# The relative-position bias of the score maxima taken from the fp32 bias tile by products, in an eight-core transformer kernel

### Which function is being tuned?

```python
# x (8, 512, 256), ctx_1024 (8, 64, 256), float32; 16 heads of 16
x = x + _L0_xattn_ref(_layernorm(x), ctx_1024, wq, wk, wv, wo, rel_bias)   # the change acts here
x = x + _L0_ffn_ref(_layernorm(x), router_w, router_b, expert_w, expert_b) # top-1 of 8 experts
x = x + _L1_xattn_ref(_layernorm(x), ctx_1024, ctx_1024, ...)
x = x + _L1_ffn_ref(_layernorm(x), fast_b, w_fc, w_proj, u, v, gate)

# in _L0_xattn_ref: T = 512 tokens, S = 64 keys
bias = transpose(rel_bias[bucket(s - t)], (2, 0, 1))[None]   # 32 buckets, 16 heads; a function of s - t
scores = einsum('bhtd,bhsd->bhts', q, k) + bias
weights = softmax(scores, axis=-1)
```

### Which lines change?

The DMA program stores the lines once, in fp32 and head by head (16 rows of 896 bytes), and reads back only bst, now with the token innermost (512 pieces of 640 bytes in each half of the partitions). The bf16 lines and bmax are gone, with their copy on VectorE and a memset on GpSimd. In the m pieces of c = 1 the one bf16 product with bmax becomes four fp32 products, one for each head pair r: bst is the stationary operand, 128 or 32 tokens wide, the identity is the moving one, and the output is strided in PSUM. In sb/1 four products of 320 columns become eight of 160. The product of the lines is turned: the heads are now its output partitions. The orders of the engines stay as they are but for the pieces that are gone (bm on the DMA queue, bl on VectorE).

```diff
-        lines32, lines16 = sb("lines32", [JL, 2, 2, NP]), sb("lines16", [JL, 2, H], BF16)
-        bmax = sb("bmax", [P, 2, S, H], BF16)
-        bst = sb("bst", [P, TB, NP])
+        bst = sb("bst", [P, NP, TB])
...
+        lines32 = flat(dg[0:H])[:, 0:NL]
...
-        ld32 = nc.dram_tensor("bias_lines32", (2, NL, NP), F32, kind="Internal").ap()
-        ld16 = nc.dram_tensor("bias_lines16", (NL, H), BF16, kind="Internal").ap()
+        ld32 = nc.dram_tensor("bias_lines32", (H, NL), F32, kind="Internal").ap()
...
             def line_store(c):
-                sp.wait_ge(lines16_ready, 1)
-                sp.dma_start(ld16.rearrange("(a p) h -> p a h", p=JL), lines16[:]).then_inc(lines_stored, 16)
-                sp.wait_ge(lines32_ready, 2)
+                sp.wait_ge(lines32_ready, 1)
+                sp.dma_start(ld32, lines32).then_inc(lines_stored, 16)
+
+            def bias_tokens(c):
+
+                sp.wait_ge(lines_stored, 16)
                 for half in range(2):
-                    sp.dma_start(ld32[half].rearrange("(a p) n -> p a n", p=JL), lines32[:, :, half]).then_inc(lines_stored, 16)
-
-            def bias_keys(c):
-
-                sp.wait_ge(lines_stored, 48)
-                sp.wait_ge(zeroed, 1)
-                for tile, rows in enumerate((P, TB - P)):
-                    src = bass.AP(ld16.tensor, tile * P * H, [[H, rows], [1, S * H]])
-                    sp.dma_start(bmax[0:rows, tile].rearrange("p s h -> p (s h)"), src).then_inc(bmax_loaded, 16)
-
-            def bias_tokens(c):
-
-                sp.wait_ge(lines_stored, 48)
-                for half in range(2):
-                    src = bass.AP(ld32.tensor, half * NL * NP, [[NP, S], [1, TB * NP]])
-                    sp.dma_start(bst[half * S:(half + 1) * S].rearrange("p t n -> p (t n)"), src).then_inc(bst_loaded, 16)
+                    src = bass.AP(ld32.tensor, half * NL, [[1, S], [2 * NL, NP], [1, TB]])
+                    sp.dma_start(bst[half * S:(half + 1) * S], src).then_inc(bst_loaded, 16)
...
             def bias_lines(c):
...
-                for a in range(2):
-                    last = pe.matmul(psum("bl", c)[0:JL, a * H:(a + 1) * H], c_s["onehot"][0:NB, a * JL:(a + 1) * JL], rel_s[:],
-                                     start=True, stop=True)
+                last = pe.matmul(psum("bl", c)[0:H, 0:NL], rel_s[:], c_s["onehot"][0:NB, 0:NL], start=True, stop=True)
...
             def max_scores(l, k):
...
-                    terms = [(q16[l][:, m, i * P:(i + 1) * P], kbh[l][:, m])]
+                    last = pe.matmul(psum(name, c)[:], q16[l][:, m, i * P:(i + 1) * P], kbh[l][:, m],
+                                     start=True, stop=True)
                     if biased(l, c):
-                        pe.wait_ge(identb_ready, 1)
-                        pe.wait_ge(bmax_loaded, 32)
-                        terms.append((identb[:], bmax[:, i, :, m * 2 * PJ:(m + 1) * 2 * PJ]))
-                    products(psum(name, c)[:], terms).then_inc(filled(name, c)[0], 1)
+                        pe.wait_ge(bst_loaded, 32)
+                        rows = min(P, TB - i * P)
+                        own = psum(name, c)[0:rows].rearrange("p (s r h) -> p r h s", r=PJ, h=2)
+                        for r in range(PJ):
+                            last = pe.matmul(own[:, r], bst[:, m * PJ + r, i * P:i * P + rows],
+                                             ident.rearrange("p (h s) -> p h s", h=2), start=False, stop=True,
+                                             skip_group_check=True)
+                    last.then_inc(filled(name, c)[0], 1)
...
             def score_bias(c):
                 pe.wait_ge(bst_loaded, 32)
-                for r in range(PJ):
-                    own = psum("s0", c, r).rearrange("p (m w) -> p w m", m=KT)[:, 0:TB]
-                    pe.matmul(own, ident, bst[:, :, r * KT:(r + 1) * KT],
+                for m in range(KT):
+                    for r in range(PJ):
+                        pe.matmul(psum("s0", c, r)[:, m * W:m * W + TB], ident, bst[:, m * PJ + r],
                                   start=False, stop=False, skip_group_check=True)
```

More of the change, by code:

```diff
@@ L110 @@
     "sp": """
-        xa/0 xb/0 lk0/0 xb/1 lc/0 xa/1 lo/0 lq0/0 ls/0 le0/0 bs/0 le1/0 bm/0 bt/0 lr/0 lv0/0 lf/0 lk1/0 lb/0 lv1/0
-        lp/0 tw/0 tf/0 tg/0 tx/0 tu/0 ya/0 yb/0 ya/1 yb/1
+        xa/0 xb/0 lk0/0 xb/1 lc/0 xa/1 lo/0 lq0/0 ls/0 le0/0 bs/0 le1/0 bt/0 lr/0 lv0/0 lf/0 lk1/0 lb/0 lv1/0 lp/0
+        tw/0 tf/0 tg/0 tx/0 tu/0 ya/0 yb/0 ya/1 yb/1
     """,
@@ L123 @@
     "dve": """
[L124 to L130, removed]
+        n0t/0 n0s/0 n0a/0 n0t/1 n0b/0 n0s/1 n0a/1 n0c/0 n0b/1 n0c/1 ka0/0 sa/0 q0/0 k0/0 m03/0 m01/0 m00/0 m02/0 q0/1
+        a0/0 m00/1 m01/1 g0/0 a1/0 m02/1 f0/0 m03/1 we0/0 d0/0 va0/0 sf/0 we1/0 we2/0 r0/0 we3/0 ob0/0 oa0/0 n1a/0
+        d0/1 n1b/0 n1c/0 g1/0 r0/1 ka1/0 x1/0 ob0/1 va1/0 g/0 oa0/1 oh/0 n1a/1 n1b/1 n1c/1 st/0 x1/1 xm/0 xn/0 gs/0
+        g/1 oh/1 b/0 ea0/0 xm/1 eb0/0 xn/1 eb1/0 gs/1 ea1/0 eb2/0 ea2/0 n2t/0 n2s/0 b/1 eb0/1 n2a/0 ea0/1 n2b/0 n2c/0
+        ea2/1 n2s/1 eb2/1 n2t/1 n2a/1 n2b/1 m13/0 m12/0 m11/0 m10/0 n2c/1 f1/0 m13/1 m10/1 d1/0 m11/1 m12/1 r1/0
+        ob1/0 oa1/0 n3a/0 sr/0 n3b/0 n3c/0 d1/1 x3/0 r1/1 ob1/1 oa1/1 n3a/1 l/0 n3b/1 n3c/1 c0/0 x3/1 c1/0 c3/0 l/1
+        c2/0 c0/1 c2/1 c1/1 c3/1 ya/0 yb/0 ya/1 yb/1
     """,
@@ L360, in xattn_ffn @@
             for k in ("kraw_ready", "kbs_ready", "vb_ready", "q32_ready", "q16_ready", "rdx_ready"))
-        lines32_ready, lines16_ready, lines_stored, bmax_loaded, bst_loaded = (
-            sem(n) for n in ("lines32_ready", "lines16_ready", "lines_stored", "bmax_loaded", "bst_loaded"))
+        lines32_ready, lines_stored, bst_loaded = (sem(n) for n in ("lines32_ready", "lines_stored", "bst_loaded"))
         identb_ready = sem("identb_ready")
@@ L461, in _ @@
                 lp=load(ld_wp, (wp_s[:], wp)), lf=load(ld_fc, (wfc_s[:], wfc)), ls=load(ld_side, (u_s[:], u), (vfb_s[:], vfb)),
-                bm=bias_keys, bt=bias_tokens, tf=ternary_in(0), tg=ternary_in(1), tw=ternary_out(0), tx=ternary_out(1),
+                bt=bias_tokens, tf=ternary_in(0), tg=ternary_in(1), tw=ternary_out(0), tx=ternary_out(1),
                 tu=side_out, ya=store(0), yb=store(1)))
@@ L470, in _ @@
             pool.memset(neghalf[:], -0.5)
-            pool.memset(bmax[:, 1], 0.0).then_inc(zeroed, 1)
             for l in range(2):
@@ L556, in line_copy @@
                 act.wait_ge(*filled("bl", c))
-                for a in range(2):
-                    act.activation(lines32[:, a].rearrange("p h (r m) -> p h r m", m=KT),
-                                   psum("bl", c)[0:JL, a * H:(a + 1) * H].rearrange("p (m r h) -> p h r m", m=KT, h=2),
-                                   ACT.Copy).then_inc(lines32_ready, 1)
+                act.activation(lines32, psum("bl", c)[0:H, 0:NL], ACT.Copy).then_inc(lines32_ready, 1)
+                act.wait_ge(lines32_ready, 1)
+                act.sem_inc(freed[HOMES["bl", c][0]], 1)
             def high_x(n):
@@ L736, in tables @@
                 dve.tensor_copy(identb[:], ident).then_inc(identb_ready, 1)
[L738 to L743, removed]
             def keys(l):
@@ L764, in piece @@
                     dve.wait_ge(*filled(f"va{l}", c))
-                    dve.wait_ge(zeroed, 2)
+                    dve.wait_ge(zeroed, 1)
                     if l == 1:
@@ L1055, in _ @@
             run("dve", dict(
-                k0=tables, bl=line_copy, **scales(G_MOE, moe_maxima, moe_after), **scales(G_FFN, lambda: None, ffn_after),
+                k0=tables, **scales(G_MOE, moe_maxima, moe_after), **scales(G_FFN, lambda: None, ffn_after),
                 ka0=keys(0), ka1=keys(1), va0=values(0), va1=values(1), q0=queries, **{f"m{l}{k}": maxima(l, k) for l in range(2) for k in range(I * KT)},
```

### What does the profiler show before the change?

How to read it: one execution, slowest core, us unless ns; L and a number is a source line. 1 busy time by engine, 2 the same in 40 slices (tenths; PEclk the granted TensorE clock), 3 DMA queues, 4 the chain that set the end, 5 groups by cost and what they waited for, 6 DMA issues and landing times.

```text
span 117.9 us, 2196 instructions; the slowest of 8 cores (115.9 to 117.9 us)
## 1 busy us (share of the span) xinstructions
PE 101.1 (86%) x741; PEld 64.5 (55%) x741; DVE 83.1 (70%) x219; ACT 62.3 (53%) x124; POOL 22.8 (19%) x51
## 2 busy tenths in 40 slices
PE   0396999886988899999999999799895898999980
PEld 0354774453545585554444456464573487878850
DVE  0244436768999798688989986954746457999881
ACT  4000559276993372598991025496571513999700
POOL 8722520000000220200003702029602002000050
PEclk9999999999999999999999999999999999999999
DMA  3899997999950000007044000131300000000004
GB/s 56 209 203 288 327 206 83 264 303 356 340 227 0 0 6 0 0 3 95 0 89 92 0 0 0 34 63 23 66 0 0 6 0 0 0 0 6 0 28 152
DMA packets 9551, 10.39 MB, mean 88 GB/s; under 512 B 6492, under 2 KB 7972, under 8 KB 9028
## 3 DMA queue, kind: packets, MB, share of 16 engines
q1 hardware_dynamic: 9444, 10.22, 33.7%
q10 hardware_dynamic: 96, 0.03, 0.1%
HBM read 8.39 MB, written 0.55 MB: 76 GB/s over the span
## 4 chain that ended last, share of the span: by engine, by line
PE 50%; DVE 29%; DMA 6%; issue 5%; ACT 4%; SPq 2%; POOL 1%; DVEq 0%; POOLq 0%
PE ps L1081 15%; PE ps L1343 6%; PE ps L1351 6%; PE ps L1344 6%; DMA x<-x 6%; DVE rl L1040 5%; DVE ew_s L1036 4%; DVE mx L884 4%; PE ps L1138 3%; DVE x L909 2%; DVE st L912 2%; DVE sfc L1000 2%; PE ps L1201 2%; ACT rdx L653 2%; PE ps L1315 2%
## 5 line engine op out<-in xcount | busy, mean ns | idle before, releaser
L487 POOL TENSOR_TENSOR rstd<-ve,neghalf 128x2 f32<-128x2 f32 x8 | 5.6, 698 | 51.9 <-DVE ve L854 51.9
L884 DVE TENSOR_REDUCE mx<-ps 128x8 bf16<-128x512 f32 x16 | 10.2, 679 | 4.4 <-PE ps L1081 4.4
L604 ACT ACTIVATE prob<-ps 128x512 f32<-128x512 f32 x16 | 8.3, 606 | 2.8 <-PE ps L1221 2.8
L566 ACT ACTIVATE xT<-ps 128x512 f32<-128x512 f32 x4 | 2.4, 598 | 13.5 <-PE ps L1138 13.4
L1343 PE MATMUL ps<-ewh,rh 128*128 128x512 f16 x24 | 9.1, 379 | 0.0
L1344 PE MATMUL ps<-ewl,rh 128*128 128x512 f16 x24 | 9.1, 379 | 0.0
L861 DVE TENSOR_SCALAR xn<-x,mv,rstd 128x256 f32<-128x256 f32 x16 | 6.0, 409 | 3.8 <-POOL rstd L487 3.8
L843 DVE BATCH_NORM_STATS2 st<-x 128x6 f32<-128x256 f32 x8 | 3.2, 422 | 7.9 <-DMA x<-x 7.6
L704 ACT ACTIVATE prob<-ps,cs 128x256 f32<-128x256 f32 x16 | 6.6, 467 | 4.0 <-PE ps L1406 4.0
L1138 PE MATMUL ps<-con_s,xn 128*128 128x128 f32 x32 | 6.1, 320 | 2.7 <-DVE xn L861 1.6
L1081 PE MATMUL ps<-wvo_s,att 128*128 128x256 f32 x32 | 7.8, 388 | 0.6 <-DVE att L898 0.6
(11 more groups left out here) (191 smaller groups left out, 245.2 us busy)
## 6 DMA issues: line engine op xcount, KB each, us to landing
ew_s<-ew SPq DMA_DIRECT2D x2, 1024.0 KB, 8.8
wvo_s<-wvo SPq DMA_DIRECT2D x2, 512.0 KB, 9.7
wfc_s<-wfc SPq DMA_DIRECT2D x1, 1024.0 KB, 11.8
wp_s<-wp SPq DMA_DIRECT2D x1, 1024.0 KB, 14.1
bst<-bias_lines SPq DMA_DIRECT2D x2, 320.0 KB, 6.6
x<-x SPq DMA_DIRECT2D x4, 128.0 KB, 4.2
wkq_s<-wkq SPq DMA_DIRECT2D x1, 512.0 KB, 12.4
out<-x SPq DMA_DIRECT2D x4, 128.0 KB, 1.8
```

The lines of the kernel that those rows point to most:

```text
L604: act.activation(prob[l][:].rearrange("p (m r) t -> p m r t", m=KT)[:, :, r, cols(c)], psum(f"s{l}", c, r)[:].rearrange("p (m t) -> p m t" ...
L884: dve.tensor_reduce(dst, src, X, ALU.max).then_inc(emptied(f"m{l}{k}", c)[0], 1)
```

### What were the times without the change?

| what | value |
|---|---|
| time, median of 3 runs | 120.91 us (119.67 to 121.17) |
| the profiled execution: its own time, and the span of its slowest core | 119.7 us, 117.9 us |
| granted TensorE clock, all cores | 0.997 to 1.000 |
| busy: PE, VectorE, ScalarE, GpSimd | 86%, 70%, 53%, 19% |
| chain that ended last: PE, VectorE, DMA, issue, ScalarE | 50%, 29%, 6%, 5%, 4% |
| the four products of m00/1 and m01/1 start at | 22.55, 22.77, 22.98 and 23.20 us; g0/0 at 23.41 us |
| DMA of the lines: stores issued, read-back of bmax issued | 6.5 to 7.9 us, 15.2 and 15.6 us |

### Did it help?

Change in run time: +4.7%.

The change made the kernel slower: 125.69 us (124.84 to 126.78, 7 runs) against 120.51 us (119.67 to 121.80, 7 runs), ratio 1.047, 95% interval 1.042 to 1.053. That is 5.2 us, and lies above the range of the prediction. Ratios here leave out executions that count as disturbed (one die over 1% slower than the other at a lower clock, or the time over 1.5% above the fastest), the profiled one after the change among them; the medians of all seven divide to 1.043.

A forecast was written before the change was run, and what follows sets the result against it. PE's order was taken to set the pace from 22 to 36 us, VectorE right behind. Products added 3.0 us, 0.49 us absorbed, leaving about 2.5: 120.9 + 2.5 = 123.4 us; predicted 123.3 us, 8 in 10 between 121.4 and 125.0.

The forecast's parts named there:

- The price of the products: Four m pieces of c = 1: eight fp32 instructions, 0.96 us, replace a 0.21 us bf16 product; +0.75 us each, +3.0 us in all.
- the gap ahead of the scores: PE's wait for ScalarE ahead of the scores of c = 1: absorbs only 0.49 us of the added product time.
- The 1.10 us ahead of the transposed maxima: PE's gap there: no slack, since VectorE waited 1.15 us for f0/0, issued after the same scores, so it shifts too.
- The hope that the narrow products of 32 tokens would be faster: Rival for the m pieces: under 0.12 us an instruction, later waits swallow a microsecond, ending about 121.3 us; no own chance.
- The DMA part is off the path: Read-back of bst: landed about 23.4 us, wanted at 22.8 us, expected some 2 us earlier, near 21 us; no cost added.
- The 22.8 us: Time at which bst is now wanted by the bias products of the m pieces of c = 1.
- If bst landed late, it would be nearer 125 us: Rival on the bst read-back: a late landing puts the kernel nearer 125 us; no chance of its own given.

### Why was the prediction wrong?

The prediction was 123.3 us, 121.4 to 125.0, from one term: sixteen fp32 products on the path of TensorE (PE) for 2.5 us. The kernel took 125.69 us, 5.2 us more than before. The direction was right; the size was half of what came, because a second term, PE's wait for the bias tile bst, was set to zero.

**The main cause.** The products that add the bias to the maxima now read bst, and bst lands too late for them. It landed at 21.0 to 24.5 us, mean 23.2, while PE came to the first piece that needs it at 19.7 to 22.2 us and was ready to use it 0.2 us later. PE waited 0.8 to 3.7 us on seven of eight cores, and on four of them its clock then fell to half, which cost another 1.6 to 2.5 us. With the same products reading a tile of zeros that waits for no transfer, the kernel took 121.34 us, 1.5% above before; the changed kernel itself, on the same chip, 124.56 us, 4.0% above. So about three fifths of the loss is the wait and the clock, two fifths the products.

**The price of the products: right on the path, with two small errors that cancel.** It was put at 0.96 us for the eight fp32 instructions of a piece and at 2.5 us in all. They measured 0.89 us with 128 tokens and 0.99 us with 32, and the way from the first of the four score pieces to the transposed maxima grew from 6.25 to 8.72 us, 2.47 us, on every core that did not wait. The pieces grew from 0.43 to 1.10 us with 128 tokens and to 1.31 us with 32, 3.1 us in all where 3.0 was forecast, and the gap ahead of the scores absorbed 0.66 us by the starts where 0.49 was forecast. The 1.10 us ahead of the transposed maxima was indeed no slack: that gap was 1.11 us after, with everything moved. The hope that the narrow products of 32 tokens would be faster came to nothing. In whole times, with the wait gone, the products cost 1.5%, interval 0.7 to 2.3%; the 2.5 us of the path are 2.1%.

**"The DMA part is off the path": this step failed.** It argued that bst had landed at about 23.4 us, was wanted at 22.8, and would come 2 us earlier without the other stores and without bmax, near 21 us. The reading was already low: on the core that it was taken from, the second half was issued at 16.6 us and took 7.4 us, so it landed at 24.0 us. On the eight cores it had landed at 23.2 to 24.1 us, mean 23.7, and it landed at 23.2 us in the mean after: 0.5 us earlier, not 2 us, and on that core 0.5 us later. Two reasons were tested. With the tile filled from other data that no store precedes, issued at 7.9 us in the mean, it still landed at 20.6 to 23.4 us, mean 21.9; with the store put back, and only one of four bias products kept, it was issued at 14.6 us and landed at 21.8 us on the same chip. So the issue was not the bound; ahead of bst on the same queue stand two megabytes of expert weights in both, and how much of the delay is theirs alone was not tried. With pieces of 5,120 bytes in place of 640 it came only about 0.4 us sooner after its issue. Nor did the removed stores matter much: the one store that is left was issued at 5.90 us on the slowest core and took 8.99 us to land, until 14.9 us, where the last of the three had landed at 15.2 us before.

**It read one core.** The 22.8 us was the slowest core's time of need, 22.55 us plus one product. The other cores before came there at 20.5 to 22.3 us, and each of them waits for its own transfer. A core that arrived early by 2 us used to end early by 2 us; now it stands and waits, and can lose its clock on top. The slowest core is then the one with the latest data, or the worst fall of the clock behind the wait.

**The clock was left out.** "If bst landed late, it would be nearer 125 us" was the right rival, but it had no chance of its own and no price for what an idle PE does to the clock. With ten filling products in place of the idle time no core of the profiled execution fell below a mean clock of 0.996, and from the first bias product to the transposed maxima it took 8.6 us, where a core that had been idle and then ran at half clock had taken 11.0 us.

### What carries over to other kernels?

When a change lets an early consumer read a tile that so far only a later consumer needed, compare the landing of that tile with the new time of need on every core, and take the landing as measured: here a transfer with two megabytes ahead of it on its queue landed at 21.8 us when issued at 14.6 us and at 21.9 us when issued at 7.9 us. A margin of less than the spread between the cores (2 us here) is no margin. And price a new wait on TensorE with the clock that it may lose: where the clock fell behind idle stretches of 1.2 to 3.6 us, they cost 1.4 to 2.5 us more behind them.

### What did the runs show of the hardware that was not expected?

- The clock fell after short gaps, and not on every core alike: of two cores of one execution with idle stretches of 1.27 and 1.30 us, the first (core 4) fell to 0.54 and the second (core 5) stayed at 1.00. Their rows (stretch, length, PE busy, granted clock, DMA share, GB/s):

```profile
26.00:28.00 2.00, 2.00 (x15) 0.54 0.95 296
...
26.00:28.00 2.00, 2.00 (x20) 1.00 0.87 275
```

- The stride of an fp32 operand in SBUF counts. As the moving operand, one value in every 32 bytes: sixteen instructions of 160 columns took 4.79 us; contiguous: 2.34 us. As the stationary operand of 128 tokens at the same stride: eight instructions 1.8 to 1.9 us in place of 0.9 us; of 32 tokens 1.02 us, hardly more than 0.99. Pairs of neighbours at a stride of 32 bytes, as the kernel before read them, had cost nothing: 0.29 us for 320 columns. The Trainium skill, SBUF — State Buffer, Door 1: The DMA port swizzle, has a note that accesses reach full bandwidth with at least two in one line of 16 bytes; the trace agrees in that single values at 32 bytes took double the time and pairs did not.
- The same note says that "any non-contiguous PSUM access pattern significantly slows down matmuls". For these fp32 products the measurement differs and decides: the bias products write PSUM with a stride of 32 bytes and take 0.89 us for eight instructions of 128 columns, 0.87 ns a column; those of the fp32 scores write it contiguously, 16 in 2.27 us by the starts, 0.89 ns a column.
- A stationary operand of 32 columns is no cheaper than one of 128: 0.99 against 0.89 us for eight instructions.
